# A fused decoder layer: row scales and two head norms on GpSimd, a last out-projection in two parts, another order of the slots

## The edit

- The multiply by row scales moves from VectorE to GpSimd. ScalarE now copies values and scales from PSUM to SBUF in one instruction, where it copied only the scales, and the scales' matmuls stand in cell 0 of the slot, no longer in cell 7 of the slot before.
- The head norms of tiles 2 and 3 move to GpSimd (ON_POOL).
- The last cross out-projection is in two parts: the bias and three chunks at the head of its slot, the fourth in cell 1.
- The last row tile's absolute maximum is computed from the raw rows' maximum and minimum; before, it was taken from the normalized rows.
- VectorE computes the last pair's probabilities of heads 2 and 3, and two of the four roundings of the last MLP tile; MLP tiles 0 and 1 have one maximum over 2048 columns, where they had four over 512 and one over their results.
- x's first tile is loaded ahead of the biases; the orders within a slot and the slots and cells of most units are others.

```diff
+ON_POOL = 2
 CELLS = 2 * HG
 NS = SLOTS
-TAIL = LAG + NS + 2
+TAIL = LAG + NS + 1
+DVE_QUARTERS = (1, 3)
...
 
-FEED = (-5, -2, 2, 4)
-QKV_NORM = (-3, 1, 4, 8)
-
-W_ABS_AT = (-2, -1, 1, 1, 2, 3, 3, 4, 4, 5, 5, 6)
-W_ABS, W_SUM, W_QUANT = -2, 8, 10
+FEED = (-5, -3, 2, 3)
+QKV_NORM = (-1, 1, 6, 9)
+
+W_ABS_AT = (0, 0, 1, 2, 2, 3, 3, 4, 4, 5, 6, 6)
+W_ABS, W_SUM, W_QUANT = 0, 7, 10
 
 
 CROSS_OUT = (13, 17, 20, 24)
 
 
-MLP_QUARTERS = (((16, True), (16, False), (16, False), (17, False)), ((18, False), (19, True), (19, False), (20, True)),
-                ((21, False), (22, False), (22, False), (23, False)), ((26, True), (27, True), (27, True), (28, True)))
+MLP_QUARTERS = (((16, True), (16, True), (16, False), (17, False)), ((19, True), (19, True), (19, True), (19, False)),
+                ((22, True), (22, False), (22, False), (23, True)), ((26, False), (26, False), (27, False), (27, False)))
 MLP_TURN = MLP_DOWN = (18, 21, 24, 28)
...
+def by_dve(m, j):
+
+    return m == NS - 1 and j in (2, 3)
+
+
+def whole(t):
+
+    return t < NT - 2
...
+    (-3, 0, "self_qk", 0, 0), (-3, 0, "self_qk", 0, 1), (-3, 4, "self_v", 0),
+    (-2, 0, "self_qk", 1, 0), (-2, 3, "self_kT", 0), (-2, 4, "self_qT", 0),
+    (0, 3, "cross_kT", 0), (0, 3, "self_qk", 1, 1), (0, 3, "self_v", 1),
+    (3, 2, "self_kT", 1), (3, 3, "self_qT", 1), (3, 4, "self_qk", 2, 0),
+    (4, 1, "self_qk", 2, 1), (6, 0, "cross_kT", 1), (6, 4, "cross_v", 0),
+    (6, 7, "self_v", 3), (7, 0, "self_kT", 2), (7, 2, "self_qT", 2),
+    (7, 3, "cross_kT", 2), (7, 5, "self_qk", 3, 0), (7, 6, "self_qk", 3, 1),
+    (8, 1, "cross_v", 2), (8, 1, "cross_kT", 3), (8, 3, "cross_v", 3),
+    (8, 4, "self_v", 2), (8, 7, "cross_v", 1), (10, 1, "self_qT", 3),
+    (10, 3, "self_kT", 3),
...
-        u[2].append(("cross_qT", cross_q_tile(s)))
+        u[3].append(("cross_qT", cross_q_tile(s)))
     t = cross_out_tile(s)
     if t is not None:
-        u[0 if t == NT - 1 else 5 if t == cross_tile(s) else 0].append(("cross_out", t))
+        u[1 if t == NT - 1 else 5 if t == cross_tile(s) else 0].append(("cross_out", t))
     if x1_tile(s) is not None:
         u[1].append(("feed", "x1", x1_tile(s)))
     if self_tile(s) is not None:
         u[3].append(("self_out", self_tile(s)))
     if x2_tile(s) is not None:
-        u[5 if x2_tile(s) == NT - 1 else 3].append(("x2T", x2_tile(s)))
-    for early, cell in ((True, 3), (False, 5)):
+        u[1 if x2_tile(s) == NT - 1 else 3].append(("x2T", x2_tile(s)))
+    for early, cell in ((True, 2), (False, 6)):
         for t, n in mlp_chunk(s, early):
             u[cell] += [("gate", t, n), ("up", t, n)]
     for t in mlp_turn(s):
         for n in range(NF):
-            u[3 + n].append(("hT", t, n))
+            u[4 + n].append(("hT", t, n))
...
+        def spread(s):
+
+            return cv[:, NT - 1, :, :].rearrange("p h d -> p (h d)") if s < LAG + 2 else sx[0][:, 0, :]
...
+                    pending = list(fs)
+                    load_feed(pending.pop(0))
                     sp.dma_start(ball, bias_rows).then_inc(bias_raw, 16)
-                    pending = list(fs)
                     sp.dma_start(gcol[:], gcol_in).then_inc(cols_in, 16)
                     sp.dma_start(ccol[:], ccol_in).then_inc(cols_in, 16)
-                    load_feed(pending.pop(0))
...
-                        if on(s - 3) or on(s - LAG - 3):
-                            pe.wait_ge(norm, upto("norm", s - 1))
+                        if on(s - 4) or on(s - LAG - 4):
+                            pe.wait_ge(r_read, upto("r_read", s - 2))
...
-                        bank_free(s)
+                        bank_free(s + int(which == "self") + int(which == "cross"))
...
-                        if which == "self" and (on(s - 2) or on(s - LAG - 2)):
-                            pe.wait_ge(r_read, upto("r_read", s))
...
-                                    mm = pe.matmul(out_ps[(s - 1) % 2][j * HD:(j + 1) * HD, (2 + k) * P:(3 + k) * P],
+                                    mm = pe.matmul(out_ps[s % 2][j * HD:(j + 1) * HD, (2 + k) * P:(3 + k) * P],
...
+                    def out_projection(u, chunks):
+
+                        kind, ps = u[0], shared_ps[C.bank[u]]
+                        w, b, k, lag = (woT, D, 1, LAG) if kind == "cross_out" else (wproj, 0, 0, 0)
+                        if 0 in chunks:
+                            freed(pe, u)
+                            if u[1] == 0:
+                                pe.wait_ge(wo_in if k else wproj_in, 16)
+                            pe.matmul(ps[:], ones16[64:67, :], bias16[64:67, b:b + D], start=True, stop=False)
+                        for c in chunks:
+                            pe.wait_ge(norm, upto("norm", NG * u[1] + c + 2 + lag))
+                            mm = pe.matmul(ps[:], oT[:, k, (c + lag) % NG, :], w[:, c, :], start=False, stop=c == NC - 1)
+                        return mm
...
+                            mm = out_projection(u, range(NC - 1 if u == ("cross_out", NT - 1) else 0, NC))
...
+                        if s == CROSS_OUT[-1]:
+                            out_projection(("cross_out", NT - 1), range(NC - 1))
...
-                            if n == 7:
-                                row_scales(s + 1)
+                            if n == 0:
+                                row_scales(s)
...
+                            act.activation(spread(s).rearrange("p (a k n) -> p a k n", a=2, k=2)[:, :, first:last, :],
+                                           out_ps[s % 2].rearrange("p (a k n) -> p a k n", a=2, k=2)[:, :, first:last, :],
+                                           ACT.Copy).then_inc(r_read, step("r_read", s))
...
+                            top_sum(c - 1, 2)
+                            read_scales(s)
                             cross_exp(c, 0)
-                            top_sum(c - 1, 2)
+                            cross_exp(c, 1)
                             top_sum(c - 1, 3)
-                        elif k == 3:
-                            cross_exp(c, 1)
                         elif k == 4:
+                            rest_exp(c, 0)
+                            rest_exp(c, 1)
+                            self_exp(s, 0)
+                            self_exp(s, 1)
                             top_sum(c, 0)
-                            rest_exp(c, 0)
-                            self_exp(s, 0)
                         elif k == 5:
-                            rest_exp(c, 1)
-                            self_exp(s, 1)
-                        elif k == 6:
+                            self_exp(s, 2)
+                        elif k == 7:
                             top_sum(c, 1)
                             cross_exp(c, 2)
-                            self_exp(s, 2)
-                        elif k == 7:
                             cross_exp(c, 3)
                             self_exp(s, 3)
...
+                    def probability(m, j):
+
+                        if on(m) and by_dve(m, j):
+                            dve.wait_ge(crest, upto("crest", (m, j)))
+                            dve.wait_ge(cexp, upto("cexp", (m, j)))
+                            dve.tensor_tensor(cS(m, j), cS(m, j), cW(m, j), ALU.subtract).then_inc(
+                                dprob, step("dprob", (m, j)))
...
-                    def norms(s):
...
+                        if t == NT - 1:
+                            dve.wait_ge(dve_rows, upto("dve_rows", ("aggr", t)))
                             dve.wait_ge(pool_rows, upto("pool_rows", ("quant", t - 1, 2)))
...
+                            dve.tensor_reduce(ext[:, 0:1], x2t, AXX, ALU.max).then_inc(dve_rows, step("dve_rows", ("hi", t)))
+                            dve.tensor_reduce(ext[:, 1:2], x2t, AXX, ALU.min, negate=True).then_inc(
+                                dve_rows, step("dve_rows", ("lo", t)))
+                            dve.wait_ge(dve_rows, upto("dve_rows", ("lo", t)))
+                            dve.tensor_tensor(ext[:, 0:1], ext[:, 0:1], mv[:, 0:1], ALU.subtract).then_inc(
+                                dve_rows, step("dve_rows", ("above", t)))
+                            dve.wait_ge(dve_rows, upto("dve_rows", ("above", t)))
+                            dve.wait_ge(pool_rows, upto("pool_rows", ("ln", t, 1)))
+                            dve.scalar_tensor_tensor(ext[:, 0:1], ext[:, 1:2], mv[:, 0:1], ext[:, 0:1], ALU.add, ALU.max).then_inc(
+                                dve_rows, step("dve_rows", ("wide", t)))
+                            dve.wait_ge(dve_rows, upto("dve_rows", ("wide", t)))
+                            dve.tensor_tensor(a, ext[:, 0:1], mcol[:, 1:2], ALU.mult).then_inc(
+                                dve_rows, step("dve_rows", ("amax", t)))
...
-                            multiplied(dve, "h", t, n)
-                            dve.tensor_reduce(hmx[:, n:n + 1], hh[:, n, :], AXX, ALU.max, apply_absolute_value=True).then_inc(
-                                h_dve, step("h_dve", ("max", t, n)))
```

(134 more changed lines are left out.)

54 lines of the change are left out of this document (27 added, 27 removed).

## The program it belongs to

```python
x = x + self_attn(layernorm(x))            # 16 heads of 32, causal, layernorm of q and k in each head
x = x + cross_attn(layernorm(x), ctx)      # 16 heads, softmax over the 32 largest scores of a row
x = x + ffn(layernorm(x))                  # 512 -> 2048 -> 512, silu(gate) * up

# cross_attn
scores = einsum('bhsd,bhnd->bhsn', Q, K) / sqrt(32)
top, idx = top_k(scores, 32)
out = (softmax(top) @ V[idx]) @ Wo.T + bo

# ffn: rows rounded to 8 bits, weights to -1, 0, 1
act_quant(x):    s = 127 / max(|x|, over a row); round(x * s) / s
weight_quant(w): s = 1 / mean(|w|);              clip(round(w * s), -1, 1) / s
```

## Where the time went without the edit

| what | value |
| --- | --- |
| time before, median of 3 runs | 562.39 us (561.47 to 563.46) |
| the profiled execution's own time | 552.71 us |
| its span, slowest core (3) | 550.9 us |
| spans of the 8 cores | 541.1 to 550.9 us |
| busy over the span | PE 398.9 (72%), VectorE 442.3 (80%), ScalarE 347.6 (63%), GpSimd 232.2 (42%) |
| top-k: maxima in wa, replacements in wa | 143.1 and 149.8 us on VectorE, 224 each |
| VectorE's longest wait: self maxima for ScalarE's score copies | 33.5 us in 17 times |
| one chunk's maximum of the MLP (hmx) | 676 ns, x16 |
| first load of the chain that ended last (wa) | 10.33 us, begun at 3.04 us |

### One profiled run, no edit

How to read it: one execution, slowest core, us unless ns; L and a number is a source line. 1 busy time by engine, 2 the same in 40 slices (tenths; PEclk the granted TensorE clock), 3 DMA queues, 4 the chain that set the end, 5 groups by cost and what they waited for, 6 DMA issues and landing times.

```text
span 550.9 us, 8598 instructions; the slowest of 8 cores (541.1 to 550.9 us)
## 1 busy us (share of the span) xinstructions
PE 398.9 (72%) x2494; PEld 225.1 (41%) x2494; DVE 442.3 (80%) x977; ACT 347.6 (63%) x828; POOL 232.2 (42%) x306
## 2 busy tenths in 40 slices
PE   1886899948999776668795778478658654464875
PEld 0342534623445454344353555343345332342533
DVE  3624747464989999979989897999998999999261
ACT  1125527334668784999989489984737784476521
POOL 2063212201271335255455436373664546456712
PEclk9989589988899987875797757897888797597997
DMA  7997773422225042235222424100102110002010
GB/s 186 326 321 177 216 247 109 140 61 59 68 65 151 2 173 42 93 96 192 78 77 75 133 43 165 65 2 1 39 10 49 49 30 20 1 2 57 21 38 20
DMA packets 23246, 50.94 MB, mean 92 GB/s; under 512 B 5024, under 2 KB 13216, under 8 KB 19360
## 3 DMA queue, kind: packets, MB, share of 16 engines
q1 hardware_dynamic: 23200, 50.39, 30.1%
HBM read 38.82 MB, written 3.15 MB: 76 GB/s over the span
## 4 chain that ended last, share of the span: by engine, by line
DVE 23%; ACT 23%; PE 21%; issue 16%; POOL 8%; SPq 4%; DMA 3%; ACTq 0%; DVEq 0%; POOLq 0%
DVE top L1150 8%; DVE wa L1157 8%; PE bank L825 5%; PE bank L869 4%; SPq L616 4%; ACT PT L1019 4%; ACT mlp L1113 4%; ACT sP L1039 3%; ACT wa L1047 2%; PE bank L837 2%; ACT wa L1032 2%; POOL srs L1489 2%; DMA wa<-in_wa 2%; ACT top_exp L1062 2%; PE bank L901 2%
## 5 line engine op out<-in xcount | busy, mean ns | idle before, releaser
L1157 DVE MATCH_REPLACE8 wa<-top,wa 128x512 f32<-128x512 f32 x224 | 149.8, 676 | 0.0
L1150 DVE MAX8 top<-wa 128x8 f32<-128x512 f32 x224 | 143.1, 681 | 0.0
L1517 POOL TENSOR_TENSOR wa<-wa 128x512 f32<-128x512 f32 x56 | 70.5, 1273 | 82.4 <-ACT wa L1053 82.3
L1019 ACT ACTIVATE PT<-bank 128x512 f32<-128x512 f32 (+3 forms) x128 | 65.6, 522 | 24.1 <-PE bank L725 23.9
L797 PE MATMUL bank<-ck_stack,cq_stack 128*128 128x512 f32 x64 | 36.7, 573 | 32.3 <-DMA cq_stack<-part 26.0
L1047 ACT ACTIVATE wa<-wa,cnb 128x512 f32<-128x512 f32 x56 | 40.9, 731 | 26.4 <-POOL cnb L1524 26.2
L1304 DVE TENSOR_REDUCE snb<-sP 128x2 f32<-128x256 f32 (+3 forms) x32 | 25.8, 815 | 33.5 <-ACT sP L1032 33.5
L825 PE MATMUL bank<-wa,xT 128*128 128x512 f32 x96 | 50.4, 665 | 2.6 <-ACT xT L947 2.1
L880 PE MATMUL bank<-mlp,late 128*128 128x512 fp8e4 x128 | 35.0, 423 | 18.0 <-DVE late L1267 12.4
L1053 ACT ACTIVATE wa<-wa,cnb 128x512 f32<-128x512 f32 x56 | 39.4, 735 | 4.8 <-DVE wa L1157 4.8
L725 PE MATMUL bank<-ident,sP 128*128 128x128 f32 x160 | 33.3, 325 | 12.2 <-ACT PT L1019 10.5
(11 more groups left out here) (144 smaller groups left out, 775.7 us busy)
## 6 DMA issues: line engine op xcount, KB each, us to landing
stage<-in_mlp SPq DMA_DIRECT2D x24, 1024.0 KB, 5.8
ck_stack<-part SPq DMA_DIRECT2D x64, 64.0 KB, 2.0
wa<-in_wa SPq DMA_DIRECT2D x4, 768.0 KB, 11.1
cq_stack<-part SPq DMA_DIRECT2D x64, 48.0 KB, 2.0
late<-x_rows SPq DMA_DIRECT2D x8, 256.0 KB, 2.7
late<-in_x SPq DMA_DIRECT2D x4, 256.0 KB, 11.2
mlp<-in_ctx_t SPq DMA_DIRECT2D x1, 1024.0 KB, 11.0
mlp<-in_wck SPq DMA_DIRECT2D x1, 1024.0 KB, 13.0
```

What stands on the lines that cost most here:

```text
L1019: act.activation(PT[C.turned_into(label)][:, 0:n], turned_ps[C.bank_of(label)][:, 0:n], ACT.Copy).then_inc(turned_read, step("turned_read" ...
L1150: dve.max(top8[:, c % 2, j, r, :], src).then_inc(topk, step("topk", (c, r, "max", j)))
L1157: dve.match_replace(cW(c, j), top8[:, c % 2, j, r, :], src, REPLACED).then_inc(topk, step("topk", (c, r, "replace", j)))
L1517: pool.tensor_tensor(cS(m, j), cS(m, j), cW(m, j), ALU.subtract).then_inc(cprob, step("cprob", (m, j)))
```

## Forecast, written ahead of the run

VectorE was taken as the limit in the search, a chain of short steps after it. The terms -8.6 + 3 - 6 gave about -12 us, rounded to -11 for start losses: 551.5 us, range 541 to 562.

## Timing with the edit

Run time went down by 3.4%.

The changed kernel takes 535.5 us (median of 10 runs, 532.67 to 539.87), the kernel before beside it 561.93 us. The ratio is 0.9658 with a 95% interval of 0.9607 to 0.9709. In some executions the cores of one die show a lower granted clock and the time is some per cent longer (the changed kernel once, 560.31 us); the 561.93 us has them in it, while the ratio and the times in the table of the experiments leave them out, so that the ratio stands for 536.0 against about 555.0 us, 19 us. The profiled execution took 535.21 us, its slowest core 533.4 us, and the cores lie closer together than before (529.6 to 533.4 us).

A forecast was written before the change was run, and what follows sets the result against it.

The forecast's parts named there:

- Work taken off VectorE: Search stretch: row-scale multiplies (5.3 us), two head norms (2.4 us) and wider MLP maxima (0.9 us) save 8.6 us on VectorE.
- ScalarE's wider copies and new hand-overs: Search stretch: ScalarE, busy 76%, copies twice the columns; with new hand-overs, 3 us of the gain is put back.
- Tail: After the search, one chain of short steps: out-projection, roundings, probabilities and row maximum together save 6 us.
- The last out-projection in two parts: Tail: three of four steps of the last out-projection (3.65 us) go ahead, saving 2.7 us.
- the last probabilities on VectorE: Tail: the last two probabilities leave GpSimd (2.55 us in a row) for VectorE (about 0.65 us each), saving 1.2 us.
- The row maximum: Tail: the row maximum no longer waits for the whole row norm, saving about 0.7 us.
- The four roundings: Tail: half of the four 0.67 us roundings goes to VectorE in parallel, saving 1.3 us.
- x first: Start: loading x first gives nothing, since x is hidden behind the 10.3 us load of wa.
- The way to the other side: Search slots: late self maximum starves ScalarE's exponentials, costing 1 us in each of 16 slots, about 567 us; slower given 0.15.

## Review

### Why the prediction had the direction and not the size

The forecast was 551.5 us, 11 us less; the kernel takes 535.5 us, a ratio of 0.9658, or 19 us. VectorE was named as the limit, and that holds: of the 14.8 us by which the mean core ends earlier, 13.0 us lie in the stretch of the top-k search (390.6 to 377.6 us) and 2.0 us ahead of it. The rest up to 19 us is the slowest core, which now lies closer to the mean, and what the profiled executions differ from the median.

The main cause of the outcome was not in the sum: VectorE waits less in the search, because its list of work and the plan of slots (when x is fed, when queries and keys are normed, the weights summed and the projections made) were changed to fit each other. Its idle time there fell from 22.6 to 16.1 us, half of the 13.0 us, and 8.2 of the 13.0 us were won in slots 7 and 8, the first two of the search. With the plan of these early slots alone put back the kernel took 556.5 us, 0.9986 (0.9912 to 1.0060) of the kernel before, and the search 389.0 us with 26.8 us of idle time. With two of the list's moves alone made in the old kernel, the second self maximum and the reciprocals later in the slot, nothing was gained either (0.9966, 0.9926 to 1.0007). What these runs do not tell is how much the plan is worth by itself: 7.1 of the 11.4 us lost in the search with the old plan are one wait, for tile 3's queries and keys, which the old list with the old plan does not have in this size (1.2 us). The reverse, the new plan under the old lists, was not run.

The forecast could not see this where it looked. It read VectorE as busy 343.2 of 362 us from 150 us on, but the search begins at 112.7 us, and 10.1 of the 22.6 us of idle time lie ahead of 150 us.

- **Work taken off VectorE, forecast -8.6 us: measured -6.2 us of work, and not a gain by itself.** In the search the multiplies by row scales were 4.4 us, counted up to the start of the next instruction (the forecast took their full length of 0.33 us each), the maxima of the first two MLP tiles 0.7 us, and one head norm 1.1 us; the other head norm had stood ahead of the search. With the multiply back on VectorE and the second self maximum back beside the first, the search took 382.5 us, 5.0 us more. With the maxima alone put back it took 382.4 us: there the multiply on GpSimd gains nothing, as the freed time turns into waits for ScalarE in front of the self maxima.
- **+3 us for ScalarE's wider copies and new hand-overs: the step that failed most.** ScalarE's copies did grow by 3.4 us (7.5 to 10.9 us over the span), and it is GpSimd that waits for them, not VectorE. VectorE's idle time in the search did not grow but fell by 6.5 us. The forecast had taken it as given.
- **Tail, forecast -6 us: measured +0.3 us** (40.0 us from the end of the search to VectorE's end before, 40.3 us after). The last out-projection in two parts was to give 2.7 us and the last probabilities on VectorE 1.2 us; the stretch in which both stand grew by 1.1 us. The three chunks ahead stand in front of the values on TensorE and hold them back; in one part again, the stretch took 0.5 us less. The probabilities on VectorE are done in 1.31 us, but TensorE is then busy with MLP matmuls of tile 2 (2.40 us) which now stand there. The row maximum was to give 0.7 us. The stretch from the last row tile's addition to the first multiply of its MLP did fall by 1.7 us, but on core 0 TensorE first ends the transposes and the 16 matmuls of the down-projection of tile 2, at 509.03 us, when the row has been ready since 508.34 us; so what of the 1.7 us is the row maximum's is not separated. The four roundings, two of them on VectorE, were to give 1.3 us; from the reciprocal ahead of them to VectorE's last instruction it now takes 9.6 instead of 8.7 us.
- **x first, forecast 0: not separated.** The first maximum came 2.0 us earlier, with x's load and the whole start changed at once. That this stretch depends on the plan is shown by the 8.0 us that it lost with the early slots' plan put back.
- **The way to the other side, a late self maximum that starves ScalarE: there in kind, not in cost.** ScalarE does wait for self maxima with the late one (4.1 us in the search, and 0.0 us with the two together), but VectorE did not lose by it: with the two together the search took 4.9 us more. It would have lost with the multiply left on VectorE: there the late maximum made the search 6.5 us longer (389.0 against 382.5 us), since ScalarE's copy came 2.8 us later in the slot and the multiply waited for it. In the kernel before the late one gains nothing either (393.2 against 390.6 us): the wait moves to the reciprocals and the sum of squares.

So the direction was right for a reason that the runs bear out in part, VectorE's work in the search. That the number was not further off is luck: 6 us that the tail did not give stand against 9.5 us between the forecast 3 us of loss and the 6.5 us of idle time that were gained.

### What to carry to other kernels

Where one engine is busy 95% of a stretch, look at its idle time by slot from the very start of the stretch and not only at the work that leaves it: here the first two slots held half of the idle time and most of the gain. Work taken off such an engine can come back as a wait in front of another instruction: here moving the multiply gained only together with the late maximum. A wait moved back in a list came out at the next instructions that need the same producer, so a list and the plan that feeds it are forecast as one. In a tail, a step that is shortened or put ahead counts only if the next engine is waiting for it, and a matmul put ahead stands in front of whatever becomes ready behind it.

### What the runs showed of the hardware

With the last roundings shared between VectorE and GpSimd, GpSimd's instructions took longer while VectorE rounded. After the row scale both engines start at once; VectorE and GpSimd, changed kernel, core 0:

```profile
521.12 0.88 DVE L1315 TENSOR_SCALAR stage<-stage,hcol 128x512 f32<-128x512 f32 x2
521.17 0.48 POOL L1533 TENSOR_TENSOR hcol<-hcol,wscale 128x1 f32<-128x1 f32 x1 [12.22 <-DVE hcol L1311]
521.63 1.60 POOL L1538 TENSOR_SCALAR stage<-stage,hcol 128x512 f32<-128x512 f32 x2
```

GpSimd's product of one column took 0.48 us where it took 0.19 us at 501.92 us, with VectorE idle, and one of its two roundings 0.93 us where the median is 0.69 us; all 8 cores show the same. TensorE began the transposes 1.6 us after the reciprocal, and 1.1 us in the kernel before. The Trainium skill says in "SBUF — State Buffer", section "SBUF: two separate sides", that the port pair which VectorE and GpSimd share is an exclusive lock: whichever starts first of a GpSimd operation and a VectorE operation in a 2-port mode holds it for its whole instruction, and the other is blocked. By that rule GpSimd would stand still while VectorE rounds, and the trace agrees: VectorE's first rounding began 0.05 us ahead of GpSimd's product and took 0.48 us, and the product ended 0.05 us behind it. No run here keeps the roundings apart in the changed kernel.

GpSimd did the head norm of 1,024 columns in 1.91 us, where 2.5 us was estimated from its 1.27 us for 512, and VectorE needs 1.22 us for the same. A multiply of 256 columns took it 0.73 us, where 0.64 us was estimated.
